# Two column mixes in one 32-column set, and the squares summed by products with ones and on VectorE

**Profile.** One profiled execution on the slowest core, in us unless ns is written; L12 is line 12 of the kernel. 1 busy time (PEld: TensorE's weight loads), 2 busy tenths in 40 slices (PEclk: granted clock), 3 DMA queues, 4 the chain that ended last, 5 costly groups with the idle time before them and its releaser, 6 DMA issues.

```text
span 558.1 us, 8493 instructions; the slowest of 8 cores (555.4 to 558.1 us)
## 1 busy us (share of the span) xinstructions
PE 474.9 (85%) x3318; PEld 253.1 (45%) x3318; DVE 397.3 (71%) x585; ACT 309.7 (55%) x455; POOL 213.3 (38%) x138
## 2 busy tenths in 40 slices
PE   1959565779989897989898879669999999999996
PEld 0324233336565554545464557523444444444444
DVE  1578979989798898999989865897664444444324
ACT  3576714756768575858666686584343333333222
POOL 2544805524262524243434431013444444444122
PEclk9879787989999898989999999969999999999999
DMA  7999606980101010201001710000111111111111
GB/s 216 344 335 323 208 1 62 295 309 2 23 2 22 1 22 0 24 1 14 9 1 15 240 65 1 0 1 0 58 56 40 55 39 56 39 56 39 56 58 57
DMA packets 19848, 43.90 MB, mean 79 GB/s; under 512 B 7888, under 2 KB 8912, under 8 KB 18784
## 3 DMA queue, kind: packets, MB, share of 16 engines
q1 hardware_dynamic: 19232, 39.17, 23.6%
q10 hardware_dynamic: 576, 4.19, 2.4%
HBM read 34.93 MB, written 8.42 MB: 78 GB/s over the span
## 4 chain that ended last, share of the span: by engine, by line
PE 56%; DVE 29%; ACT 6%; issue 5%; DMA 2%; ACTq 1%; DVEq 0%; POOL 0%; SPq 0%
PE ps L719 29%; DVE area L1038 5%; DVE area L1143 4%; PE ps L540 4%; DVE mxp L1126 4%; PE ps L564 3%; PE ps L611 3%; ACT area L825 3%; PE ps L587 2%; PE ps L588 2%; PE ps L693 2%; DMA xT<-x 2%; DVE area L1117 2%; DVE area L1115 2%; PE ps L592 2%
## 5 line engine op out<-in xcount | busy, mean ns | idle before, releaser
L719 PE MATMUL ps<-area,WH 128*128 128x512 f16 (+1 forms) x528 | 152.9, 373 | 1.3 <-DVE area L1271 1.3
L919 POOL TENSOR_TENSOR area<-area 128x1024 f16<-128x1024 f32 x24 | 56.3, 2348 | 135.4 <-ACT area L825 135.4
L719 PE MATMUL ps<-area,WL 128*128 128x512 f16 (+1 forms) x264 | 98.4, 373 | 0.0
L825 ACT ACTIVATE area<-area 128x1024 f16<-128x1024 f32 x64 | 67.8, 1059 | 43.0 <-PE ps L613 42.5
L1126 DVE TENSOR_REDUCE mxp<-ps 128x1 f32<-128x512 f32 x128 | 82.7, 684 | 12.3 <-PE ps L567 10.5
L815 ACT ACTIVATE area<-ps 128x512 f32<-128x512 f32 x128 | 71.7, 596 | 18.0 <-PE ps L592 11.7
L719 PEld LDWEIGHTS ps<-area,WH 128*128 128x128 f16 x528 | 51.4, 98 | 61.1 <-DVE area L1271 2.7
L967 POOL TENSOR_TENSOR yT<-xrT,xT 128x512 f32<-128x512 f32 (+1 forms) x32 | 40.0, 1251 | 82.0 <-DVE xrT L1287 82.0
L611 PE MATMUL ps<-area 128*128 128x129 f16 x512 | 59.1, 222 | 8.2 <-DVE xrT L1156 6.6
L564 PE MATMUL ps<-area 112*128 112x512 f16 x128 | 49.8, 394 | 17.1 <-DVE area L1117 11.1
L1285 DVE TENSOR_TENSOR xrT<-area,yT 128x512 f32<-128x512 f32 (+1 forms) x33 | 29.7, 900 | 45.4 <-ACT yT L882 44.7
(11 more groups left out here) (159 smaller groups left out, 789.8 us busy)
## 6 DMA issues: line engine op xcount, KB each, us to landing
xT<-x SPq DMA_DIRECT2D x16, 1024.0 KB, 14.9
out<-yT SPq DMA_DIRECT2D x31, 256.0 KB, 2.5
xT<-W SPq DMA_DIRECT2D x2, 2048.0 KB, 20.4
xT<-x_own SPq DMA_DIRECT2D x4, 1024.0 KB, 24.6
xT<-x_own ACTq DMA_DIRECT2D x4, 1024.0 KB, 11.5
WL<-w_qk SPq DMA_DIRECT2D x1, 1792.0 KB, 16.3
area<-bias_vectors SPq DMA_DIRECT2D x16, 96.0 KB, 3.9
area<-bias_vectors SPq DMA_DIRECT2D x16, 48.0 KB, 4.6
```

The costliest lines, as they stand in the source:

```text
L719: mm = pe.matmul(bank(n % 4)[:, 0:z - a], wp[:, k, e * P:(e + 1) * P], gp[s][:, k, a:z], start=(k == 0 and l == 0), stop=(k == TB - 1 and ...
L825: nc.scalar.activation(Phi[j % 2], P32[j % 2], ACT.Copy).then_inc(hi_done, 1)
L919: nc.gpsimd.tensor_tensor(Plo[j % 2], P32[j % 2], Phi[j % 2], ALU.subtract).then_inc(lo_pool, 1)
```

**Old kernel.**

| what | value |
|---|---|
| measured time, median of 3 runs | 560.63 us (560.4 to 560.99) |
| profiled execution, span of its slowest core (core 1) | 558.1 us |
| spans of the 8 cores | 555.4 to 558.1 us |
| granted TensorE clock, mean by die | 0.947 and 0.948 |
| busy over the span: PE, DVE, ACT, POOL | 474.9, 397.3, 309.7, 213.3 us |
| x loads (xT<-x) | 16 of 1024 KB, 14.9 us from issue to landing (median) |

**Task.**

```python
def reference(x, w_in, w_qk, w_out, rel_bias, W, b, threshold):   # x: (4, 64, 64, 1024)
    x = x + L0(gn(x), w_in, w_qk, w_out, rel_bias)                # attention with a bias by distance
    x = x + L1(gn(x), W, b, threshold)                            # gated product, thresholded
    return x

def gn(v, G=32, eps=1e-5):            # groups of 32 of the 1024 channels, over all 4096 tokens
    g = v.reshape(B, 64, 64, G, 32)
    m, s = mean(g, (1, 2, 4)), var(g, (1, 2, 4))
    return ((g - m) / sqrt(s + eps)).reshape(v.shape)

def L0(x, w_in, ...):                 # x: (b, c, f, t)
    xi = einsum('bcft,hc->bhft', x, w_in)   # the "xr" mix: 64 channels c to 8 heads h
    ...                                     # softmax attention of each head over t
    return einsum('bhft,ch->bcft', out, w_out)
```

**Change tried.**

- Both mixes have 16 columns now (8 heads by 2 values of f), side by side in one 32-column set. One product set per group gives both, and one transposing job per group turns both: 8 jobs, not 12. VectorE takes each turned bank pair apart by two copies.
- The sum of x comes from a second product set per group, with a 32-column set whose second column is ones. It adds up in PSUM banks 4 and 5 over all groups.
- 13 of the 32 squared tiles are summed by TensorE into the same banks, with a set whose first column is ones, in four products of 256 columns each. The other 19 are added on VectorE into one running sum, which goes through the same four products at the end. GpSimd has no work in stage 1.
- Slots of x come free after the second product set of a group (`x_used`). At the end of the stage one reduction of banks 4 and 5 gives both sums, two small multiplications part them, and one product spreads them.

```diff
@@ -51,8 +51,10 @@
 SW = 32 + 2 * NH
 SQBUFS = 8
 DVE_NORM = 4
-POOL_SQ = tuple(n for n in range(NT - 4) if n % 8 in (1, 3, 6) and n != 26) + (NT - 4, NT - 3)
-DVE_SQ = tuple(n for n in range(NT) if n not in POOL_SQ)
+PE_SQ = tuple(n for n in range(NT) if n % 8 in (1, 4, 6) or n == NT - 1)
+DVE_SQ = tuple(n for n in range(NT) if n not in PE_SQ)
+QT = T // TG
+WCOLS = 32 + 33
 
 
...
@@ -119,15 +123,15 @@
         WL = sb("WL", [P, TB, T], F16)
         wqkH = sb("wqkH", [P, CB, 2 * HF], F16)
         wqkL = sb("wqkL", [P, CB, 2 * HF], F16)
-        NP32 = 3 * P + 4 + FC + P // NH + 3
+        NP32 = 3 * P + 4 + FC + P // NH + 5
         pack32 = sb("pack32", [P, NP32], F32)
         pack16 = sb("pack16", [P, P + T], F16)
         mxmask = sb("mxmask", [TB, TB, P], F16)
-        wt = sb("small_weights", [P, 48 + 32 + TB + 1], F32)
-        kx = wt[:, 0:48]
-        ky = wt[:, 48:80]
-        bcol = wt[:, 80:80 + TB]
-        thrc = wt[:, 80 + TB:80 + TB + 1]
+        wt = sb("small_weights", [P, WCOLS + TB + 1], F32)
+        kxy = wt[:, 0:32]
+        row_sum, row_sq = wt[:, 33:65], wt[:, 32:64]
+        bcol = wt[:, WCOLS:WCOLS + TB]
+        thrc = wt[:, WCOLS + TB:WCOLS + TB + 1]
         KH = sb("KH", [P, FC, NC], F16)
         KL = sb("KL", [P, FC, NC], F16)
...
@@ -261,9 +265,10 @@
         su_pe, su_read, su_st = sem("setup_products"), sem("bias_vectors_read"), sem("bias_vectors_stored")
         wq_hi, wq_lo, wq_up, wq_pool = sem("wqk_head"), sem("wqk_rest"), sem("wqk_upscaled"), sem("wqk_rest_pool")
         ones_rdy = sem("one_set")
-        y_mixed, mixed, acc_zero = sem("groups_y_mixed"), sem("groups_mixed"), sem("sums_zeroed")
-        sq_rdy, sq_dve, sq_pool = sem("squares"), sem("squares_added_vector"), sem("squares_added_pool")
-        y_out, xr_out = sem("y_copied"), sem("xr_copied")
+        mixed, x_used = sem("groups_mixed"), sem("groups_summed")
+        sq_rdy, sq_dve, sq_pe = sem("squares"), sem("squares_added_vector"), sem("squares_added_tensor")
+        raw_out = sem("mixed_copied")
+        sums_rdy = sem("sums_ready")
         tr_rdy, tr_read = sem("mixed_transposed"), sem("mixed_transposed_read")
         mom_rdy, gm_rdy, var_rdy, root_rdy = (sem(n) for n in ("moments", "group_means", "variance", "root"))
         off_rdy = sem("offsets_ready")
...
@@ -366,12 +371,6 @@
             return bass.AP(tensor=src.tensor, offset=src.offset, ap=[[1, P], *[list(d) for d in list(src.ap)[1:]]])
 
 
-        JOBS = [job for g in range(NG) for job in ([("y", g)] + ([("xr", g // 2)] if g % 2 else []))]
-
-        def job_bank(n):
-
-            return {len(JOBS) - 2: 2, len(JOBS) - 1: 4}.get(n, 6)
-
         def piece(p):
 
             n = min(p, UNITS - 1)
@@ -387,7 +386,7 @@
                 s = q % SLOTS_X
                 if q >= SLOTS_X:
 
-                    sp.wait_ge(mixed, (q - SLOTS_X) // 2 + 1)
+                    sp.wait_ge(x_used, (q - SLOTS_X) // 2 + 1)
                     sp.wait_ge(sq_rdy, 2 * (q - SLOTS_X) + 2)
                 sp.dma_start(xslot[s], x[2 * q:2 * q + 2].rearrange("i p t -> p i t")).then_inc(x_ld[s], 16)
 
@@ -465,53 +464,59 @@
                 pe.matmul(bank(6)[:, 5 * NH:5 * NH + 1], wlast[0:NC, :], wio[0:NC, 2 * NH - 1:2 * NH], start=True, stop=True).then_inc(su_pe, 1)
 
 
-            def transpose_job(n):
-                what, g = JOBS[n]
-                src = y_raw[g % 2] if what == "y" else xr_raw
-                pe.wait_ge(y_out if what == "y" else xr_out, 2 * (g + 1))
-                if job_bank(n) == 6:
-
-                    pe.wait_ge(tr_read, n + 1)
+            def transpose_job(g):
+                pe.wait_ge(raw_out, 2 * (g + 1))
+                pe.wait_ge(tr_read, 2 * g + 1)
                 for k in range(TB):
-                    mm = pe.transpose(bank(job_bank(n) + k // 4)[:, (k % 4) * P:(k % 4 + 1) * P], src[:, k * P:(k + 1) * P], ident)
+                    mm = pe.transpose(bank(6 + k // 4)[:, (k % 4) * P:(k % 4 + 1) * P], raw[g % 2][:, k * P:(k + 1) * P], ident)
                 mm.then_inc(tr_rdy, 1)
+
+            def sum_squares(of, last=False):
+                for j in range(TG):
+                    half, c = j // 2, (j % 2) * QT
+                    mm = pe.matmul(ps[32 * j:32 * j + 32, 4 + half, c:c + QT], row_sq, of[:, j * QT:(j + 1) * QT],
+                                   start=False, stop=last, skip_group_check=True)
+                return mm
+
+            def squares_of(g):
+                for n in range(TG * g, TG * g + TG):
+                    if n in PE_SQ:
+                        pe.wait_ge(sq_rdy, n + 1)
+                        sum_squares(sq[n % SQBUFS]).then_inc(sq_pe, 1)
 
             pe.wait_ge(k_ld, 16)
             for g in range(NG):
                 for u in range(2):
                     q = 2 * g + u
                     pe.wait_ge(x_ld[q % SLOTS_X], 16 * (q // SLOTS_X) + 16)
-                second = g % 2
                 tiles = [xslot[(2 * g + j // 2) % SLOTS_X][:, j % 2, :] for j in range(TG)]
                 if g >= 2:
 
-                    pe.wait_ge(y_out, 2 * (g - 1))
+                    pe.wait_ge(raw_out, 2 * (g - 1))
                 for half in range(2):
                     for j in range(TG):
-                        mm = pe.matmul(ps[32 * j:32 * j + 32, 2 + 2 * (g % 2) + half, :], ky[:, :],
+                        mm = pe.matmul(ps[32 * j:32 * j + 32, 2 * (g % 2) + half, :], kxy,
                                        tiles[j][:, half * CH:(half + 1) * CH], start=True, stop=True)
-                mm.then_inc(y_mixed, 1)
-                if g >= 1:
-                    transpose_job(JOBS.index(("y", g - 1)))
-                if second == 0 and g >= 2:
-
-                    pe.wait_ge(xr_out, g)
+                mm.then_inc(mixed, 1)
                 for half in range(2):
                     for j in range(TG):
-                        mm = pe.matmul(ps[32 * j:32 * j + 32, half, :], kx[:, 16 - 16 * second:48 - 16 * second],
-                                       tiles[j][:, half * CH:(half + 1) * CH], start=second == 0, stop=second == 1)
-                mm.then_inc(mixed, 1)
+                        mm = pe.matmul(ps[32 * j:32 * j + 32, 4 + half, :], row_sum,
+                                       tiles[j][:, half * CH:(half + 1) * CH], start=g == 0, stop=False,
+                                       skip_group_check=True)
+                mm.then_inc(x_used, 1)
                 if g == 0:
                     setup_products()
-                elif second == 0:
-                    transpose_job(JOBS.index(("xr", g // 2 - 1)))
-            for n in (len(JOBS) - 2, len(JOBS) - 1):
-                transpose_job(n)
+                else:
+                    squares_of(g - 1)
+                    transpose_job(g - 1)
+            transpose_job(NG - 1)
+            squares_of(NG - 1)
+            pe.wait_ge(sq_dve, len(DVE_SQ))
+            sum_squares(acc, True).then_inc(sums_rdy, 1)
 
             pe.wait_ge(mom_rdy, 1)
-            for s in range(2):
-                pe.matmul(bank(2)[:, 0:NGRP], ones, accg[:, s, :], start=s == 0, stop=s == 1)
-            pe.matmul(bank(3)[:, 0:TB], gavg, mom[:, 0, :], start=True, stop=True).then_inc(gm_rdy, 1)
+            pe.matmul(bank(2)[:, 0:2 * NGRP], ones, accg[:, :, :].rearrange("p s g -> p (s g)"),
+                      start=True, stop=True).then_inc(gm_rdy, 1)
             end_phase(pe, 1)
 
...
@@ -729,19 +734,13 @@
             act.wait_ge(ones_rdy, 1)
             load_table(ACT.Sqrt)
             def copy_mixed(g):
-                act.wait_ge(y_mixed, g + 1)
+                act.wait_ge(mixed, g + 1)
                 if g >= 2:
 
-                    act.wait_ge(tr_rdy, JOBS.index(("y", g - 2)) + 1)
+                    act.wait_ge(tr_rdy, g - 1)
                 for half in range(2):
-                    nc.scalar.activation(y_raw[g % 2][:, half * CH:(half + 1) * CH], bank(2 + 2 * (g % 2) + half),
-                                         ACT.Copy).then_inc(y_out, 1)
-                if g % 2:
-                    act.wait_ge(mixed, g + 1)
-                    if g >= 3:
-                        act.wait_ge(tr_rdy, JOBS.index(("xr", g // 2 - 1)) + 1)
-                    for half in range(2):
-                        nc.scalar.activation(xr_raw[:, half * CH:(half + 1) * CH], bank(half), ACT.Copy).then_inc(xr_out, 1)
+                    nc.scalar.activation(raw[g % 2][:, half * CH:(half + 1) * CH], bank(2 * (g % 2) + half),
+                                         ACT.Copy).then_inc(raw_out, 1)
 
             for n in range(NT):
...
@@ -888,13 +887,6 @@
 
         @block.gpsimd
         def _(pool):
-            nc.gpsimd.memset(acc[1], 0.0).then_inc(acc_zero, 1)
-            pool.wait_ge(acc_zero, 1)
-            for i, n in enumerate(POOL_SQ):
-                pool.wait_ge(sq_rdy, n + 1)
-                if i >= 1:
-                    pool.wait_ge(sq_pool, i)
```

(97 more changed lines are left out.)

**Predicted.** The prediction took VectorE to set stage 1's pace before the change and TensorE after it. The barrier, at 85.56 us, was to fall near 73 to 75, 11.5 earlier: 560.6 - 11.5 = 549.1 us, predicted as 549, range 545 to 554.5.

**Outcome.** The kernel now needs 1.9% less time.

The kernel took 550.66 us (median of 4 runs, 549.32 to 551.11) where the kernel before took 560.73 in the same runs: ratio 0.9814, 95% interval 0.98 to 0.9828, 10.1 us less: a gain clear of the noise, though a little under 2 per cent. The prediction was 549.0 with a range of 545 to 554.5.

The account below looks back on a forecast made before the run.

Parts of the forecast that it names:

- Off VectorE: Stage 1, VectorE's additions of squares: without GpSimd they run at 1.21 us each, 11.8 us off VectorE.
- TensorE's sums: Stage 1, TensorE: four transposing jobs fewer take 5 us off, fourteen square products add 7 us in all.
- TensorE becomes the limit: Stage 1 groups: TensorE sets the pace after the change, about 6.1 us per group, against 7 us for its loads.
- The end of the stage: Groups through at about 65 us, then 3.5 us and 3 to 4 us of tail; barrier near 73 to 75 us.
- a second transposing job at about 33 us: Early stage 1: setup products and VectorE's setup work hold the second job back to about 33 us, as before.
- From the stage to the time: Behind the stage 1 barrier: same work, moving up whole, so the 11.5 us come off the kernel's time.
- The strongest rival: Stage 1: additions stay slow without GpSimd, half-clock serial tail eats the rest; 562 us; chance of slower 0.03.

**Why the prediction held, and the step in it that failed.**

**The main cause.** VectorE set the pace of stage 1, and GpSimd's additions ran on top of VectorE's and slowed them. Before, 19 additions took 34.8 us, up to 3.4 us each; after, 23.2 us, 1.22 each. With GpSimd's 13 additions and the waits for them left out of the kernel before, the barrier of stage 1 came at 71.3 us (median of the cores) where it had been 84.5 and is 72.3 after the change. With 13 GpSimd additions that nobody reads or waits for put into the kernel after, it went back to 81.1. So 8.8 of the 12.2 us of stage 1 are what the overlap alone costs with the merged mix in place, and about 3.5 are what the merged mix gained while GpSimd still added (81.0). The path is the turned banks that VectorE read late: TensorE had waited 14.1 us for that, and waits 1.5 now. TensorE's clock took its part: behind such a wait, in the kernel with the unread additions, its last job and last square sets ran in part at 1.2 GHz (granted clock 0.50) and took 1.4 to 2.6 us longer than after the change.

**Off VectorE.** The prediction took 11.8 us off VectorE by letting its additions run at their speed without GpSimd; the traces show 34.8 less 23.2, 11.6 us. That is the right mechanism at the right size. The Trainium skill, GPSIMD Engine Reference, section Specifications, says that GpSimd's SBUF interfaces are shared with VectorE and that instructions of VectorE with two SBUF inputs contend there. The traces agree: 1.22 us alone, up to 3.4 beside GpSimd.

**TensorE's sums.** Five us were to come off for four transposing jobs fewer and 7 to be added for the square products. The traces show 6.6 off (15.3 to 8.7) and 7.7 added.

**"TensorE becomes the limit": this step failed.** The prediction summed 6.1 us per group of four tiles (its terms give 5.8 to 6.0), against 7 for their arrival, and yet named TensorE. The chain of the kernel after has 5.1 to 5.5 us of TensorE work in a group at full clock, and a wait before most of the mixing sets, 6.7 us in four waits on the slowest core. On the eight cores the last five mixing sets began on average 6.3 to 6.9 us apart, and from 10 to 60 us the DMA engines were fully busy (share 0.98 to 1.02 in the windows of the slowest core). With TensorE's 13 square sets left out the barrier came at 71.55, 0.75 us earlier and not 5.5 to 7. So until 60 us the arrival of x sets the pace. Behind it stands a tail of 12.5 us on seven cores and 14.3 on the slowest: mixing, a job, VectorE's two copies, the last job, four square sets, the reduction, the last copies.

**The end of the stage.** The prediction had the groups through at 65 us and 3.5 and 3 to 4 us behind them. These terms give 71.5 to 72.5, but it wrote 73 to 75. The terms were good: on a core with the median barrier the groups were through at 64.9 and the barrier came at 72.3. That the slowest core, at 74.45, lies in the range as written is luck, since 1.6 us of it are one slow mixing set that the prediction did not have. That 65 us was met is in part luck too: it was reached from TensorE's pace and not from that of x, and from a second transposing job at about 33 us "as before", where that job started at 36.3 us before and 31.1 after.

**Each part's share.** Moving GpSimd's additions to VectorE with the mixes left separate gave 82.85, so 1.65 us: VectorE then has 13 more additions of 1.22 us. Merging the mixes on top gave 77.35 and moving the 13 tiles to TensorE 72.3. In the other order, merging with GpSimd still at work gave 81.0 and the move from GpSimd to TensorE the remaining 8.7. The prediction gave the merge no price beyond the four transposing jobs that it saves TensorE; it is worth 3.5 to 5.5 us wherever VectorE is full, and nothing that shows when VectorE has room (71.3 with separate mixes and 13 tiles left out, 71.55 with the merged mix and 13 tiles left out).

**From the stage to the time.** The prediction moved everything behind the barrier up whole. By the median of the cores that is so: barrier 12.2 us earlier, spans 12.4 in the profiled execution (in the other three runs of the kernel after the median spans were 0.8 to 1.4 us longer, 545.9 to 546.6). The time counts the slowest core, and it moved 10.1, not the 11.5 forecast. In the profiled execution the slowest core stood 0.6 us above the median span before and 4.2 after. It is the core whose barrier came last, 2.2 us behind the median: two of its mixing sets took 3.61 and 3.54 us where 1.92 is usual, at a granted clock of 0.50 to 0.60 while they ran, so mostly at 1.2 and not 2.4 GHz, and each came after a wait of 2.04 and 2.56 us in its chain. The second of them is the last set of the stage, and the other seven cores did theirs in 1.92. A wait is not enough, though: on another core a wait of 2.04 us was followed by a set of 1.92. The Trainium skill, TensorE: Matmul & The Clock Gate, section What's actually happening, has it that the throttled state is the default and activity releases it; the trace agrees so far as both slow sets follow idle time. In the other three runs another core was the slowest, and they left no trace. No run separates the slow sets from what else makes the slowest core, so the missing 1.4 us are argued, not shown.

**The other side.** The strongest rival had VectorE's additions stay slow without GpSimd, because ScalarE and TensorE still load memory, for a time of 562 us. They did not: with both engines at work all 19 lie between 1.21 and 1.23 us.

**What to carry to other kernels.**

Before giving GpSimd a part of an elementwise load that VectorE shares, look at the minimum and the maximum of VectorE's own instructions in the overlap: here 13 tiles on GpSimd cost VectorE 11.6 us, where adding them itself takes 15.9. A sum over tiles goes well to TensorE as products with a column of ones, 0.43 us at full clock for a 128 x 1024 tile here, while it waits for loads anyway. When the pacing engine is relieved, see what the next one waits for before calling it the limit: waits ahead of the groups, where a group takes longer to arrive than to work off, point to the loads.

**What the runs showed of the hardware that was not expected.**

- The slowing goes both ways but not evenly. GpSimd's addition of 128x1024 took 2.34 to 3.45 us, VectorE's went from 1.22 to 3.4.
- It depends on the operands. In the kernel with additions that nobody reads, VectorE's copy of 128x512 from PSUM took 0.68 us in the middle of GpSimd's run, as it does without GpSimd, while the additions next to it, two SBUF inputs, took 8.80 us for three.
- It needs no shared data: GpSimd added two tiles of its own, and VectorE's additions were slowed as far as before the change (up to 3405 ns).
